# Edge labels summed by TensorE from a transposed adjacency ahead of the mask, in place of VectorE, with a new load order and new tables of turns

### What is the reference?

```python
adj_f = adj.astype(jnp.float32)                 # (32, 32, 32, 11), integers 0 or 1
output = self_feat
for d in range(2):
    A = adj_f if d == 0 else jnp.swapaxes(adj_f, 1, 2)
    A = A[:, :, :NONGT, :]                      # NONGT = 20
    cond = A.sum(-1)
    vb = A @ w_bias + b_bias
    output = output + _gat_attention(self_feat, cond, vb, Wq[d], bq[d], Wk[d], bk[d], Wout[d], bout[d])
# in _gat_attention:
    mask = cond_adj[:, :, None, :] > 0
    aff = jnp.where(mask, aff, NEG) + label_bias[:, :, None, :]
    w = jax.nn.softmax(aff, axis=-1)
```

### What was edited?

The adjacency is now loaded transposed, with (key, label) on the partitions, in three groups of 11, 11 and 10 keys (121, 121 and 110 partitions x 1024 columns), early in the load order. ScalarE turns each group into floats in place; TensorE sums the labels, weighted and unweighted, with twelve matmuls of 256 columns against block matrices that the host lays out; VectorE makes the penalty, the biased sum and one transpose for all chunks (five steps in all, and none per chunk); ScalarE copies the result into each chunk's `edgeb` (four copies of 32 partitions x 256 a chunk). The filler matmuls at two places ahead of the mask go away, the clearing of the value tiles moves behind the modulation, and the loads of w2 and w3 are split. Two PSUM places move with this, the films and the query part of `self` share one bank, and all tables of turns are new.

```diff
+KG = 11
+GROUPS = (KG, KG, S - 2 * KG)
...
-SHARED = {"pe": [("last", 0)],
-          "act": [("last", 0), ("films", 0), *_parts("selT", PARTS), *_parts("zero", NC)],
-          "dve": [("qself", 0), *(step for c in range(NC) for step in _parts(f"edge{c}", 5))],
+SHARED = {"act": [("last", 0), ("films", 0), *_parts("selT", PARTS), *_parts("zero", NC), *_parts("edge", NC)],
+          "dve": [*_parts("edge", 5), ("qself", 0)],
           "pool": [("bout", 0), ("bvp", 0), *_parts("flags", NC)]}...
 TURNS: all four strings of digits are new (which chunk's next step each engine takes, s = the shared list);
        act "sssssss000 111s020100 1122..." -> "ssssssss00 s011223123 0030..."
        dve "1101030212 01310203s3 02s2..." -> "ss0001s202 10012s1321 3130..."
...
+        masked = [b_lo[0], b_lo[1], b_lo[2], b_hi[2]]
+        edge_sum = (a_lo[3], b_lo[3])
...
+        adjs = sb("adjs", [KG * NL, len(GROUPS), B * S], I32)
+        adjf = adjs[:, :, :].bitcast(F32)
+        wblk = sb("wblk", [KG * NL, len(GROUPS), 5 * S])
+        noedge = sb("noedge", [2 * S, 2, CW])
+        edges = sb("edges", [P, 2, CB, S])
...
+            sp.dma_start(w1s[:, 0:W1AT["wq"]], w1[:, 0:W1AT["wq"]]).then_inc(ld_wc, 16)
+            sp.dma_start(wblk[:, :, :].rearrange("p g k -> p (g k)"), wblk_d).then_inc(ld_wblk, 16)
+            for g, n in enumerate(GROUPS):
+                sp.dma_start(adjs[0:NL * n, g, :], adjT[g, 0:NL * n, :]).then_inc(ld_adj[g], 16)
+            sp.dma_start(w3s[:, 0:W3AT["wq"]], w3[:, 0:W3AT["wq"]]).then_inc(ld_films, 16)
+            sp.dma_start(w2s[:, 0:W2AT["wsv"]], w2[:, 0:W2AT["wsv"]]).then_inc(ld_wsq, 16)
             sp.dma_start(selT[:, :], selT_d).then_inc(ld_selT, 16)
-            sp.dma_start(w1s[:, 0:W1AT["wq"]], w1[:, 0:W1AT["wq"]]).then_inc(ld_wc, 16)
-            sp.dma_start(w3s[:, :], w3).then_inc(ld_w3, 16)
             sp.dma_start(cst[:, :], consts).then_inc(ld_const, 16)
             sp.dma_start(w1s[:, W1AT["wq"]:W1N], w1[:, W1AT["wq"]:W1N]).then_inc(ld_w1, 16)
-            sp.dma_start(w2s[:, :], w2).then_inc(ld_w2, 16)
             sp.dma_start(rowb[:, :, :].rearrange("p a d -> p (a d)"),
                          rows.partition_broadcast(P)).then_inc(ld_rows, 16)
-            sp.dma_start(adjs[:, :, :], adj.rearrange("(t p) e -> p t e", p=P)).then_inc(ld_adj, 16)
-            sp.dma_start(wbb[:, :], wb.partition_broadcast(P)).then_inc(ld_adj, 16)
+            sp.dma_start(w3s[:, W3AT["wq"]:W3N], w3[:, W3AT["wq"]:W3N]).then_inc(ld_w3, 16)
+            sp.dma_start(w2s[:, W2AT["wsv"]:W2N], w2[:, W2AT["wsv"]:W2N]).then_inc(ld_w2, 16)
...
+                    pool.wait_ge(zeroed, 1 if name != "v2" else 1 + NC)
...
             act.wait_ge(clip_set, 1)
             act.activation(lnr[:, :], rclip[:, :], ACT.Ln).then_inc(ln_done, 1)
 
-            for c in CH:
-                last = act.memzero(vb[0][c][:, :, :, :, 0:R * DH])
-            last.then_inc(zeroed, 1)
+            for g, n in enumerate(GROUPS):
+                act.wait_ge(ld_adj[g], 16)
+                act.activation(adjf[0:NL * n, g, :], adjs[0:NL * n, g, :], ACT.Copy).then_inc(adj_float, 1)
             act.wait_ge(inverse, 1)
...
             last.then_inc(mods_done, 1)
+            for c in CH:
+                last = act.memzero(vb[0][c][:, :, :, :, 0:R * DH])
+            last.then_inc(zeroed, 1)
...
-                    act.wait_ge(l3w_mm, 1)
+                    act.wait_ge(films_mm, 1)
                     act.activation(wvp[:, :], a_lo[2][:, 0:D], ACT.Copy)
                     act.activation(bvp[:, :], a_lo[2][:, D:2 * D], ACT.Copy).then_inc(l3w_act, 1)
                 elif name == "films":
                     act.wait_ge(films_mm, 1)
-                    act.wait_ge(qself_mm, 1)
-                    act.activation(qself[:, :], a_hi[3][0:B, 0:D], ACT.Copy).then_inc(qself_in, 1)
+                    act.activation(qself[:, :], a_hi[2][0:B, D:2 * D], ACT.Copy).then_inc(qself_in, 1)
                     for k in range(4):
-                        last = act.activation(films[:, k, :], a_lo[3][:, B * k:B * (k + 1)], ACT.Identity,
+                        last = act.activation(films[:, k, :], a_hi[2][:, B * k:B * (k + 1)], ACT.Identity,
...
+                elif name == "edge":
+
+                    act.wait_ge(edge_in, 3)
+                    src = edges[S * i:S * i + S, :, :, :].rearrange("p a (g b2) s -> p a g b2 s", b2=2)
+                    for b2 in range(2):
+                        for j2 in range(2):
+                            at = S * (2 * j2 + b2)
+                            last = act.activation(edgeb[i][at:at + S, :, :, :], src[:, :, :, b2, :], ACT.Copy)
+                    last.then_inc(edge_done, 1)
...
-            def edge_bias(part, c):
-
-
-                tc = slice(T * c, T * c + T)
-                lab = adjs[:, tc, :].rearrange("p t (s l) -> p (t s) l", l=NL)
-                e = edges[:, tc, :].rearrange("p t s -> p (t s)")
-                eb = ebias[:, tc, :].rearrange("p t s -> p (t s)")
-                if part == 0:
-                    dve.wait_ge(ld_adj, 32)
-                    at[c]["wlab"] = step(
-                        dve.tensor_tensor(wlab[:, :, :], lab,
-                                          wbb[:, 0:NL].unsqueeze(1).to_broadcast([P, T * S, NL]), ALU.mult))
-                elif part == 1:
-                    at[c]["edges"] = step(dve.tensor_reduce(e, lab, AX.X, ALU.add))
-                elif part == 2:
-                    dve.wait_ge(dve_step, at[c]["wlab"])
-                    at[c]["ebias"] = step(dve.tensor_reduce(eb, wlab[:, :, :], AX.X, ALU.add))
-                elif part == 3:
-                    dve.wait_ge(dve_step, at[c]["edges"])
-                    at[c]["no_edge"] = step(dve.tensor_scalar(e, e, 0.0, NEG, ALU.is_le, ALU.mult))
-                    dve.wait_ge(dve_step, at[c]["ebias"])
-                    at[c]["b_bias"] = step(dve.tensor_scalar(eb, eb, wbb[:, NL:NL + 1], None, ALU.add))
+            def edge_bias(part):
+
+
+                half, r = part // 2, 2 * S * (part // 2)
+                if part in (0, 2):
+                    dve.wait_ge(edge_mm, 1)
+                    at[half]["noedge"] = step(
+                        dve.tensor_scalar(noedge[:, half, :], edge_sum[half][2 * S:P, :], 0.0, NEG,
+                                          ALU.is_le, ALU.mult))
+                elif part in (1, 3):
+                    dve.wait_ge(ld_cols, 16)
+                    dve.wait_ge(dve_step, at[half]["noedge"])
+                    dve.scalar_tensor_tensor(
+                        out=edges[r:r + 2 * S, 1, :, :].rearrange("p b s -> p (b s)"),
+                        in0=edge_sum[half][0:2 * S, :], scalar=colof("bedge")[0:2 * S, :], in1=noedge[:, half, :],
+                        op0=ALU.add, op1=ALU.add).then_inc(edge_in, 1)
                 else:
-                    dve.wait_ge(dve_step, at[c]["b_bias"])
-                    for b2 in range(2):
-                        own = slice(2 * S * b2, 2 * S * b2 + 2 * S)
-                        for j2 in range(2):
-                            both = edgeb[c][2 * S * j2:2 * S * j2 + 2 * S, 0, :, :]
-                            last = dve.tensor_tensor(both.rearrange("p (t g) s -> p t g s", g=2)[:, :, b2, :],
-                                                     edges[own, tc, :], ebias[own, tc, :], ALU.add)
-                    chain(last)
-                    at[c]["edgeb"] = step(dve.transpose(edgeb[c][:, 1, :, :], edgeb[c][:, 0, :, :]))
+                    dve.wait_ge(edge_in, 2)
+                    dve.transpose(edges[:, 0, :, :].rearrange("p b s -> p (b s)"),
+                                  edges[:, 1, :, :].rearrange("p b s -> p (b s)")).then_inc(edge_in, 1)
...
-                        dve.wait_ge(dve_step, at[c]["edgeb"])
+                        dve.wait_ge(edge_done, c + 1)
...
-                    dve.wait_ge(turned[c], turned_at["mask"])
-                    dve.tensor_tensor(xres[c][:, :, :], b_lo[c].rearrange("p (t d) -> p t d", d=D),
+                    for other in {c, (0, 1, 3, 2)[c]}:
+                        dve.wait_ge(turned[other], turned_at["mask"])
+                    dve.tensor_tensor(xres[c][:, :, :], masked[c].rearrange("p (t d) -> p t d", d=D),
...
-            keep_clock(a_lo[3], 4)
-
-            pe.wait_ge(ld_w3, 16)
-            for k in range(4):
-                last = pe.matmul(a_lo[3][:, B * k:B * (k + 1)], w3of(("film1", "film2")[k // 2], k % 2),
-                                 condc[:, :], start=True, stop=True)
-            last.then_inc(films_mm, 1)
+
+            pe.wait_ge(ld_wblk, 16)
+            for g, n in enumerate(GROUPS):
+                pe.wait_ge(adj_float, g + 1)
+                for c in CH:
+                    even = S * (1 - c % 2)
+                    last = pe.matmul(edge_sum[c // 2], wblk[0:NL * n, g, even:even + P],
+                                     adjf[0:NL * n, g, CW * c:CW * c + CW],
```

(113 more changed lines are left out.)

### What does the profiler show before the change?

One profiled execution on the slowest core, in us unless ns is written; L12 is line 12 of the kernel. 1 busy time (PEld: TensorE's weight loads), 2 busy tenths in 40 slices (PEclk: granted clock), 3 DMA queues, 4 the chain that ended last, 5 costly groups with the idle time before them and its releaser, 6 DMA issues.

```text
span 158.2 us, 5534 instructions
## 1 busy us (share of the span) xinstructions
PE 133.6 (84%) x2190; PEld 105.1 (66%) x2190; DVE 128.0 (81%) x439; ACT 99.8 (63%) x210; POOL 79.1 (50%) x260
## 2 busy tenths in 40 slices
PE   7999589888975999997999997794699448989992
PEld 4888448666544777775878785573487337669891
DVE  0478898999999999997556947998998999699711
ACT  3593699999688948756799897671254200374340
POOL 3075325878845202483658878888854131202800
PEclk9999956999999999999999999999659985899999
DMA  4999400000000000000000000000000000000004
GB/s 139 305 404 300 177 6 2 6 0 4 4 0 4 0 0 6 0 0 4 0 6 0 4 4 4 4 2 4 6 4 2 4 0 0 0 2 4 0 0 133
DMA packets 4634, 6.11 MB, mean 39 GB/s; under 512 B 704, under 2 KB 3936, under 8 KB 4480
## 3 DMA queue, kind: packets, MB, share of 16 engines
q1 hardware_dynamic: 3872, 5.47, 10.3%
q10 hardware_dynamic: 736, 0.30, 0.7%
HBM read 5.24 MB, written 0.52 MB: 36 GB/s over the span
## 4 chain that ended last, share of the span: by engine, by line
DVE 38%; PE 33%; POOL 19%; issue 7%; ACT 1%; POOLq 0%; DVEq 0%
POOL vb L289 17%; PE bank L883 6%; PE bank L1027 5%; PE bank L942 4%; PE bank L1014 3%; DVE pr L727 3%; DVE st L644 3%; DVE mx L723 3%; PE bank L987 2%; PE bank L952 2%; DVE edgeb L590 2%; DVE y L747 2%; PE bank L944 2%; PE bank L893 2%; DVE xm L682 2%
## 5 line engine op out<-in xcount | busy, mean ns | idle before, releaser
L289 POOL COPY vb<-vS 32x64 f32<-32x64 f32 x192 | 50.3, 262 | 17.5 <-DVE vS L691 6.3
L369 POOL TENSOR_TENSOR rstd<-var,half 128x2 f32<-128x2 f32 x16 | 11.6, 725 | 40.9 <-DVE var L652 20.4
L473 ACT ACTIVATE kx<-bank,kbias,cst 128x160 f32<-128x160 f32 (+1 forms) x48 | 21.0, 531 | 0.0
L987 PE MATMUL bank<-cst,pr 128*128 128x128 f32 x96 | 16.0, 304 | 3.6 <-ACT pr L483 3.3
L483 ACT ACTIVATE pr<-pr 128x320 f32<-128x320 f32 (+1 forms) x24 | 12.0, 520 | 9.3 <-DVE pr L727 9.2
L493 ACT ACTIVATE pr<-bank,col 128x256 f32<-128x256 f32 x32 | 13.2, 475 | 5.7 <-PE bank L1014 5.7
L987 PEld LDWEIGHTS bank<-cst,pr 128*128 128x128 f32 x96 | 11.7, 154 | 6.6 <-ACT pr L483 4.4
L487 ACT ACTIVATE kx<-bank 128x512 f32<-128x512 f32 x24 | 14.0, 598 | 3.0 <-PE bank L987 3.0
L463 ACT ACTIVATE qT<-bank,bqs 128x256 f32<-128x256 f32 x16 | 7.7, 479 | 12.8 <-PE bank L944 12.7
L974 PE MATMUL bank<-kx,qT 32*32 32x80 f32 (+1 forms) x768 | 12.9, 249 | 3.1 <-issue 1.3
L974 PEld LDWEIGHTS bank<-kx,qT 32*32 32x32 f32 x768 | 9.2, 104 | 6.1 <-issue 4.7
(11 more groups left out here) (168 smaller groups left out, 327.0 us busy)
## 6 DMA issues: line engine op xcount, KB each, us to landing
adjs<-in_adj SPq DMA_DIRECT2D x1, 1408.0 KB, 11.5
w3s<-in_w SPq DMA_DIRECT2D x1, 1024.0 KB, 7.5
w1s<-in_w SPq DMA_DIRECT2D x1, 768.0 KB, 8.7
w2s<-in_w SPq DMA_DIRECT2D x1, 512.0 KB, 9.1
out<-xres SPq DMA_DIRECT2D x4, 128.0 KB, 2.0
w1s<-in_w SPq DMA_DIRECT2D x1, 384.0 KB, 5.4
xin<-in_x SPq DMA_DIRECT2D x2, 128.0 KB, 2.8
xin<-in_x ACTq DMA_DIRECT2D x2, 128.0 KB, 3.1
```

The costliest lines, as they stand in the source:

```text
L289: return eng.tensor_copy(vb[buf(a)][c][S * r:S * r + S, :, b4, :, DH * r:DH * r + DH], src[:, :, :, DH * r:DH * r + DH])
L369: pool.tensor_tensor(rstd[c][:, :], var[c][:, :], half[:, :], ALU.pow).then_inc(rstd_done[c], 1)
L473: last = act.activation(kx[i][c][:, :, r, 0:kn], b_hi[c][:, 0:CB * kn].rearrange("p (b k) -> p b k", k=kn), ACT.Identity, bias=kbias[:, a, ...
L987: last = pe.transpose(bank[c][i][:, P * g:P * g + P], w[c][:, i, g, :, :].rearrange("p r k -> p (r k)"), ident)
```

### What were the times without the change?

| What | Before |
|---|---|
| Time, median of 3 (lowest to highest) | 160.08 us (159.47 to 161.41) |
| Profiled execution: its time / its span | 159.94 us / 158.2 us |
| PE busy | 133.6 us (84%) |
| DVE busy | 128.0 us (81%) |
| ACT busy | 99.8 us (63%) |
| POOL busy | 79.1 us (50%) |
| DVE on the edge labels (L572 to L593), seven groups | 17.3 us |
| of which L581, L583 and L593 | 0.7, 1.0 and 1.2 us |
| Chain that ended last | DVE 38%, PE 33%, POOL 19%, issue 7%, ACT 1% |
| TensorE's zero matmuls (L883) | x32, 9.2 us |
| DMA in 8 to 12 us | busy share 1.00, 404 GB/s |

### Did it help?

The edit cost 4.3% of the run time.

The change makes the kernel slower: 166.34 us (165.62 to 167.18, median of 4), against 159.78 us for the kernel before in the same comparison. The ratio is 1.0434, with a 95% interval of 1.0348 to 1.052. The profiled execution took 166.76 us, with a span of 164.9 us (before 159.94 and 158.2). My 155.5 us lay on the other side.

A forecast was written before the change was run, and what follows sets the result against it. VectorE was taken to bound the kernel between 28 and 60 us. From 160.1 us, less about 7 us of usable VectorE time, plus about 2.5 us from ScalarE, it forecast 155.5 us, range 150.5 to 160.5 us.

The forecast's parts named there:

- the mask would keep its time near 15.5 us: In the start: the mask stays near 15.5 us because VectorE ranks its keys during the label work.
- a risk of 2 us for the mask: In the start: 1.4 MB of labels and loads behind them arrive late, and TensorE's fixed order holds the mask back 2 us.
- the label matmuls, about 5 us, would replace filler of the same length: In the start, on TensorE: twelve label matmuls, about 5 us, replace filler of about the same length.
- about 7 us for the 15 us taken off VectorE: VectorE loses about 15 us of work; about 7 us of that is time the other engines can use.
- The idle 5.0 us of TensorE: Between 28 and 60 us: TensorE can save at most its idle 5.0 us.
- TensorE is over 90% busy from 60 us on: From 60 us on: TensorE is itself over 90% busy, so not all of VectorE's gain reaches the end.
- 2.5 us for a crowded ScalarE: ScalarE gets conversions, copies and later clearing; this takes back about 2.5 us of what VectorE gives.
- the first chunk's queries 2 to 4 us late: On ScalarE: clearing, 3.9 us, moves behind the modulation, before the first chunk, whose queries come some 2 to 4 us late.
- strongest way to the other side: Late labels hold the mask 2 us, crowded ScalarE delays chunks, little VectorE gain: near 163.5 us; slower by over 2%, 0.15.
- Its other half: Same unfavourable case, on ScalarE: a crowded ScalarE delays every chunk by 3 us or more.

### Why was the prediction wrong?

**The main cause of the loss: the labels land late, and the mask waits for them.** The prediction said that the mask would keep its time near 15.5 us, because VectorE ranks the keys meanwhile. It came at 23.8 us, and the kernel took 166.34 us where 155.5 were forecast. VectorE had ranked its keys at 13.9 us, much as before. But two fixed orders put the labels ahead of the mask. ScalarE reads the score, which the mask's values need, behind three conversions that wait for three loads; the last load landed at 18.2 us, and the values were ready at 20.8 us. TensorE does the label matmuls, which need the same conversions, and then the films ahead of the mask, and came to it at 23.8 us: its wait ended last. (Where the clearing of the value tiles stood ahead of the conversions and the loads were wide, the values were ready at 16.1 us and the mask still came at 22.5 us, behind the label matmuls.) With only these loads and that of the block weights widened, from 121, 121 and 110 to 128 partitions (more bytes, same work), the last landed at 12.1 us, the mask came at 17.5 us, and the kernel took 160.15 us, a ratio of 1.0023 to the kernel before where the change had 1.0434. That is about 95% of the loss (4.11 of 4.34 points).

**The step that failed was the time of the loads.** The prediction took 1.4 MB of labels and their place in the order as a risk of 2 us for the mask, put it at nothing in its sum, and put no number on when they land. The DMA rows of the two kernels for 8 to 12 us, before and after, show what the shape did:

```profile
DMA packets 447, 1.61 MB, mean 404 GB/s; under 512 B 48, under 2 KB 176, under 8 KB 403
...
q1 hardware_dynamic: 447, 1.61, 100.0%
```

```profile
DMA packets 308, 0.89 MB, mean 222 GB/s; under 512 B 32, under 2 KB 114, under 8 KB 308
...
q1 hardware_dynamic: 308, 0.89, 104.6%
```

With 16 engines busy for 4 us, a packet took 143 ns before (16 x 4.00 us / 447, at 3.6 KB on average) and 217 ns after (16 x 4.18 us / 308, at 2.9 KB). Packets of exactly 4096 bytes took 159 ns (median) in the kernel before, 284 ns in the changed one, and 159 ns again with 128 partitions, where the 8 to 12 us stretch moved 384 GB/s. In the changed kernel nearly all packets of that size are label packets; the 5120-byte packets of another load took 202 ns there and 201 ns with 128 partitions. That the number of partitions does it is shown; why the packets of 121 and 110 partitions are longer, no run tells. The Trainium skill, page "DMA: Bandwidth & Descriptors", section "Why a DMA increments its semaphore by 16 and not by 1", says that a transfer uses the largest number of engines up to 16 that divides its slowest dimension; worked out for 121 and 110 partitions this gives 11 engines, an estimate. The trace agrees: its record of completions has eleven for each label load as its data lands (the first group's from 10.5 to 12.7 us), and sixteen with 128 partitions (7.6 to 9.4 us). The eleven engines also hold up every load queued behind: of the 448 KB of w2, issued last, five of sixteen shares landed by 19.3 us and the other eleven from 24.1 to 25.4 us; with 128 partitions all sixteen landed from 18.0 to 19.6 us. From 20 to 24 us, with five engines done, the queue's share was 0.68 of 16 engines, and 11/16 is 0.69. So two things add up. A label group of 121 packets is 11 packets an engine in place of 8, which at 159 ns each would be 1.7 us in place of 1.3, an estimate; the groups landed 2.8 and 2.7 us apart, and the rest of that is the longer packets. The run with 128 partitions changed both at once, so their shares stay an estimate.

**TensorE's clock added to it.** The prediction said that the label matmuls, about 5 us, would replace filler of the same length. The size was right at full clock: 5.42 us with the wide loads. But filler needs no data and label matmuls do. TensorE waited 4.25 us for the first conversion, the granted clock went from 1.00 to 0.62 and 0.52 in the next two stretches of 4 us, and the matmuls took 8.35 us. Two kernels with wide loads and the clearing of the value tiles ahead of the conversions differ only in eight filler matmuls put into a wait of 3.7 us. Without them the label matmuls took 8.28 us and started at 0.50 of the clock (1.2 GHz); with them they took 5.35 us at 1.00 (2.4 GHz); and the kernels took 163.6 and 160.95 us (1.0263 and 1.0055 of the kernel before). That agrees with the Trainium skill, page "TensorE: Matmul & The Clock Gate", section "Part 1: The HAM clock gate", which says that the chip halves this clock when the array has been idle. In the changed kernel itself the clock's own share is small, since TensorE would have waited for the third group in any case: with that conversion done at 19.3 us and four matmuls behind it, 1.8 us at full clock, about 21.1 us, an estimate, against 22.2.

**The gain from VectorE was mis-sized.** The prediction gave about 7 us for the 15 us taken off VectorE, which it took to bound 28 to 60 us. With all 17.3 us of label work left out of the kernel before, and nothing put in its place, the time fell by 3.2 us, from 159.43 to 156.21 (ratio 0.9793, 0.9727 to 0.986). A VectorE that is busy 31.4 of 32 us bounds a stretch only as far as the others could go on without it: ScalarE was at 26.7 us and TensorE at 27.0 us there, and with VectorE freed they rose to 28.8 and 28.5 us. The idle 5.0 us of TensorE were a ceiling for this stretch, and the prediction used more than the ceiling. It also said that TensorE is over 90% busy from 60 us on; that holds to 100 us (37.35 of 40 us), but from 100 to 140 us TensorE is busy 29.95 of 40 and VectorE 36.64. In the changed kernel what came off behind the mask was 1.6 us (142.7 against 141.1 us from mask to end, in the profiled executions). It is less than the 3.2 us, and ScalarE also carries 6.6 us of copies there; but all tables of turns are new too, and no run tells the two apart.

**ScalarE's burden was seen rightly in kind and not in place.** The prediction charged 2.5 us for a crowded ScalarE, expected the first chunk's queries 2 to 4 us late on it, and named the clearing of the value tiles behind the modulation. With the wide loads ScalarE read these queries at 27.66 us; they were ready at about 25.3, when both the query and the key matmul had ended (24.25 + 1.06): 2.4 us late. But with the wide loads and the clearing moved to GpSimd they were read at 28.35 us, and the time fell by 0.9 us only: in its place ScalarE waited 5.1 us for TensorE's films. The lower clock of that run (the label matmuls took 7.11 us) hides part of what the move may give. What lies between the films and the queries on ScalarE are three expansions of the selection and three later clearings, 8.2 us (19.42 to 27.66). The kernel before had all but one of these clearings there too, 6.8 us (18.11 to 24.91). That part is read from the traces and was not tried by itself.

**The sum as measured.** The late labels, with the lower clock that came with them, cost 6.2 us at the mask; the label matmuls and the films in TensorE's order, even with wide loads, cost another 2.0 us (17.52 against 15.52); and 1.6 us came back behind it. 6.2 + 2.0 - 1.6 is 6.6 us, beside 6.7 us between the spans and 6.6 us between the medians. The 2.0 us are read from the trace; no run put the mask ahead of the label matmuls, which would test them. The prediction's strongest way to the other side, ending near 163.5 us, named this mechanism, late labels in TensorE's fixed order, and gave it too small a delay, 2 us for 8.2. Its other half, that ScalarE delays every chunk by 3 us or more, is not borne out: from the mask on the kernel is 1.6 us shorter.

### What carries over to other kernels?

A load that moves ahead of the critical step must be priced by its landing time, and its shape belongs to that price: 121 partitions moved at 222 GB/s where 128 moved at 384 (8 to 12 us), and padding the tile with rows nobody reads won back nearly everything. In a program with a fixed order, look for what stands behind each new wait, and which of several waits ends last: here the mask's values were ready 2.9 us before TensorE had done the label matmuls and films ahead of it. An engine at 98% is worth only what the next ones can use, and leaving its work out in one run (3.2 us of 17.3) tells that before the rewrite does.

### What did the runs show that I had not expected?

The time of one DMA packet of 4096 bytes rose from 159 to 284 ns by the number of partitions of the transfer alone, and loads of 128 partitions queued behind it landed late too, eleven of their sixteen shares 5 to 8 us after the first five. Filler can be worth its place twice: with the wide loads, moving 3.9 us of work into an idle stretch of ScalarE made the kernel 3.5 us slower (160.15 to 163.6 us), because the conversions behind it then started at 11.54 in place of 9.38 us, TensorE stood 3.71 us and its clock fell to half just ahead of 5.4 us of matmuls; eight matmuls on zeros took 2.65 us of that back.
